# The read-back of Q's last quarter, issued ahead of one unit's rows of maxima on SyncE

## The chip, the cores and the metric

The kernel runs on the 8 cores of one Trainium2 chip. Every core executes the same program on its own share of the data, with no exchange between cores. The metric is the device time of the slowest core, in microseconds (us).

## The reference, cut to what matters

Two transformer layers work on `x` (2 x 1024 x 256) with a context of 77 tokens. The change lies in the first, a cross attention of 16 heads of 16 channels:

```python
Q = queries @ Wq + bq                       # queries = x
K = keys @ Wk + bk                          # keys = values = the 77 context tokens
V = values @ Wv + bv
scores = einsum('hbqd,hbkd->hbqk', Qh, Kh) / sqrt(16)
out = einsum('hbqk,hbkd->hbqd', softmax(scores), Vh)
x = merge_heads(out) + queries
```

Behind it come self attention over the 1024 tokens, a second cross attention and a feed-forward part. A core has one batch element; four cores share it, and each needs the first layer for all 1024 tokens, as they are the keys of the self attention.

## The kernel before, in words

`make_plan` (from L72 on) writes out by hand one list of steps, `PLAN`. Every engine walks through this one list and takes the steps that concern it, in the list's order. So the list sets the order on TensorE (PE), ScalarE (ACT), VectorE (DVE), GpSimd (POOL) and on SyncE (SP), which issues all DMAs. SP takes its steps strictly in order: a step that waits for a semaphore holds all later DMAs back.

The first attention runs in eight **units**, u = 0 to 7: a half of the tokens (512) times four of the 16 heads. Units 0 to 3 are the first 512 tokens, 4 to 7 the last 512. The "fourth unit" of the change is u = 3. The names of the steps:

- `q0 tb mc` projects Q for half `tb` of the tokens and half `mc` of the heads. ACT and DVE split the result in two parts (a rounded one and its rest), tile `parts`.
- `rq0` (a "restack") brings the parts into tile `QK`, in the layout that the scores need, by matmuls (L577). The last quarter, `q0 1 1`, goes another way: `store` writes its parts to DRAM (`q_rows`, three DMAs, L460), and `load` reads them back into `QK1`, the tile of the second 512 tokens (two DMAs, L448). Before it issues, `load` waits on SP until all three stores have landed (semaphore `stored1`), and for a zero fill of POOL. Only units 6 and 7 need this quarter (`LATE0 = 6`).
- `max0 u v` computes scores of unit u on PE (L603); DVE takes the row maxima (L871), and POOL splits them in two parts (tile `mp`).
- `rows0 u` transposes these maxima on PE (L628). DVE copies them to tile `mrow` (L879), and SP writes them by two small DMAs (L481, 8 KB each) into extra rows of `QK`, so that the next matmul subtracts the maximum by itself. `QK0` takes the rows of units 0 to 3.
- `s0 u n` computes the scores of one head with the maximum subtracted (L652). It waits until the two DMAs of `rows0 u` have landed. ACT takes the exponential (L797).
- `pv0 u` multiplies with the values (L687), and `out0 u` transposes the result (L632), which is then divided by its denominators.

In the pass for u the list has `s0 u 0`, `s0 u 1`, `pv0 u-1`, `s0 u 2`, `s0 u 3`, `rows0 u+2`, `max0 u+3` and `out0 u-1`. Two tiles of `max0 u+3` stand earlier, behind `s0 u 0`, except for u = 3, where all four stand behind `rows0 5`. These four, `max0 6`, are the first that read what `load` brings.

Of the kernel before, what the change touches and what calls it, by code (L numbers as in the profile page):

```python
# [38 lines left out]
TPB = BLK // P  # L39
# [32 lines left out]
def make_plan():  # L72
# [14 lines left out]
    def maxes0(u, tiles):  # L87
        return [("max0", u, v) for v in tiles] if u < UNITS0 else []
# [5 lines left out]
    plan = [("warm", "start", 8), ("k0", 0), ("warm", "q0", 3), ("q0", 0, 0), ("k0", 1), ("rk0", 0)]  # L94
# [5 lines left out]
    for u in range(UNITS0):  # L100

        between = 0 if u + 3 == LATE0 else 2
        plan += [("s0", u, 0)] + maxes0(u + 3, range(between)) + [("s0", u, 1)]
        plan += [("rq0", PAIRS + n) for n in {0: (0, 1), 1: ()}.get(u, ())]
        plan += [("store", "q0", 1, 1)] if u == 0 else [("pv0", u - 1)]
        plan += [("s0", u, 2), ("s0", u, 3)] + ([("t1", 0, 0), ("t1", 0, 1)] if u == last else [])
        plan += ([("rows0", u + 2)] if u + 2 < UNITS0 else []) + maxes0(u + 3, range(between, TPB))

        plan += [("x1", u - 2)] if u >= 2 and u != last - 2 else []
        plan += [("stats", 0, 0, TPB)] if u == last - 2 else []  # L110
        plan += [("out0", u - 1)] if u else []
        plan += [("rq0", PAIRS + n) for n in {0: (2, 3)}.get(u, ())]
        plan += {1: [("load", "q0", 1, 1)], 4: [("x1", 3)], 5: [("rstd", 0, 0, TPB), ("ones", 0)], 6: [("norm", 0, 0, TPB)]}.get(u, [])

    plan += [("x1", last - 1), ("pv0", last), ("q1", 0), ("k1", 0, 0), ("out0", last), ("x1", last), ("stats", 0, TPB, NT)]
    plan += [("rq1", 0), ("q1", 1), ("rk1", 0, 0), ("rk1", 0, 1), ("rstd", 0, TPB, NT)] + halves(0, (0, 1))
# [41 lines left out]


PLAN = make_plan()  # L160
SPLITS = ("k0", "q0", "k1", "q1")
SCORES = ("s0", "s1")
# [903 lines left out]
```

How the kernel before makes its waits and increments, by code:

```python
        @block.sync  # L413
# [24 lines left out]
            def load(w):  # L438
                _load, name, tb, mc = w
                rows = rows_of[name][mc * NHEAD:(mc + 1) * NHEAD, :, tb * BLK:(tb + 1) * BLK].rearrange("(n s) r t -> s r n t", s=2)
                sp.wait_ge(*stored_by(w[1:]))
                if name == "q0":
                    sp.wait_ge(pool_zeroed, ZEROED["QK1"])
                else:
                    sp.wait_ge(st_done, (tb + 1) * NQUAD * QUAD)
                for s in range(2):
                    dst = QK[tb][s * HALF:s * HALF + BANDS * HD, mc * PAIRS // KC:(mc + 1) * PAIRS // KC, :]
                    sp.dma_start(dst.bitcast(FP32), rows[s]).then_inc(loaded[f"{name}_{tb}_{mc}"], 16)
            for w in PLAN:
                kind = w[0]
                if kind == "store":
                    split, mc = w[1:], w[-1]
                    n, (t0, count) = SPLIT_NO[split], tokens_of(split)
                    dst = rows_of[w[1]][mc * NHEAD:(mc + 1) * NHEAD, :, t0:t0 + count]
                    for part in range(PARTS):
                        sp.wait_ge(*((high_ready, n + 1) if part == 0 else READ[split]))
                        for band in BANDS_OF[w[1][0]][part]:
                            sp.dma_start(dst[:, band * HD:(band + 1) * HD, :],
                                         parts[:, n % CHUNKS, part, 0:count].bitcast(FP32)).then_inc(stored[n % CHUNKS], 16)
# [37 lines left out]
        @block.tensor  # L499
# [188 lines left out]
                return ins  # L688
            pe.wait_ge(quiet_ready, 1)
            issued = 0
```

## Time and profile before

| | us |
|---|---|
| median of 3 runs (207.44 to 210.53) | 207.94 |
| the profiled execution | 209.83 |
| its span on the slowest core, core 3 | 207.7 |
| spans of the eight cores | 201.7 to 207.7 |
| PE busy on core 3, share of the span | 186.1, 90% |
| DVE and ACT busy, share of the span | 105.8 and 105.1, 51% each |

The profile is of one execution. Its span is from the first to the last instruction of a core; the execution's own time lies 2.1 us above the span of the slowest core. Times within the trace are counted from the start of each core's span. A row of the trace gives its start, its duration, and in brackets how long the engine had been idle and what ended that.

### The profile page before, as it was taken

Reading aid. Unit: us, or ns where it says so; the run is one execution under the profiler, and the core shown is the slowest. Engines: PE = TensorE matmul, PEld = TensorE weight load, DVE = VectorE, ACT = ScalarE, POOL = GpSimd, SP = SyncE. Lnnn points to the kernel's source line nnn. Section 1 sums busy time; section 2 is a strip of 40 time slices with the busy share of each in tenths; the row PEclk is TensorE's granted clock in tenths of the full one; section 3 lists DMA queues with packets and bytes.
Section 4 is the critical chain, followed back from the end, with each engine's and each line's share of the span. In section 5 each row is a group of like instructions: output and inputs, shape, how many; then the busy total and the mean of one; then the engine's idle time right before and its main releaser. Section 6 shows DMA issues by size and latency. Waiting matters only on the chain.

```text
span 207.7 us, 3258 instructions; the slowest of 8 cores (201.7 to 207.7 us)
## 1 busy us (share of the span) xinstructions
PE 186.1 (90%) x1032; PEld 108.6 (52%) x1032; DVE 105.8 (51%) x215; ACT 105.1 (51%) x194; POOL 28.6 (14%) x84
## 2 busy tenths in 40 slices
PE   7289989996998999887799999999999889898994
PEld 3047656654634557545464444443535466554883
DVE  3033576763565395575956776740212659454000
ACT  2013433764598559432277776778781128431510
POOL 8300111132235110001000010010000400004000
PEclk9955999998799999999999999999999999999999
DMA  6895000453000004543800640900000000000001
GB/s 159 176 363 194 0 3 7 151 106 62 3 8 11 0 3 116 131 69 140 150 6 2 197 160 3 279 27 2 3 0 3 0 0 0 0 3 0 0 0 51
DMA packets 8734, 13.44 MB, mean 65 GB/s; under 512 B 560, under 2 KB 4848, under 8 KB 8720
## 3 DMA queue, kind: packets, MB, share of 16 engines
q1 hardware_dynamic: 8720, 13.25, 23.9%
q8 instruction: 9, 0.15, 0.3%
q14 instruction: 5, 0.04, 0.1%
HBM read 10.39 MB, written 2.62 MB: 63 GB/s over the span
## 4 chain that ended last, share of the span: by engine, by line
PE 60%; DVE 13%; ACT 4%; DMA 3%; issue 2%; SPq 1%; POOL 1%; DVEq 0%; ACTq 0%; POOLq 0%
PE PV L687 11%; PE PS L505 10%; PE PS L648 8%; PE PS L620 6%; PE PS L510 5%; DVE na L870 4%; PE PS L566 3%; DMA QK<-q_rows 3%; PE PS L632 3%; PE PS L577 3%; PE PS L698 2%; PE PS L603 2%; PE PS L515 2%; PE PS L652 2%; DVE A L945 2%
## 5 line engine op out<-in xcount | busy, mean ns | idle before, releaser
L799 ACT ACTIVATE prob<-PS 128x512 f32<-128x512 f32 x64 | 36.5, 598 | 15.6 <-PE PS L648 13.5
L870 DVE TENSOR_REDUCE na<-PS 128x1 f32<-128x1024 f32 x24 | 28.9, 1222 | 10.9 <-PE PS L620 10.9
L687 PE MATMUL PV<-prob,Vst 128*32 128x256 f32 (+2 forms) x352 | 31.1, 429 | 1.3 <-DVE prob L844 0.9
L648 PE MATMUL PS<-Qh,QK 128*128 128x512 f32 x64 | 26.2, 443 | 0.0
L620 PE MATMUL PS<-QK,Qh 128*128 128x512 f32 x64 | 21.8, 424 | 3.9 <-DVE na L870 2.3
L797 ACT ACTIVATE prob<-PS 77x512 f32<-77x512 f32 x32 | 17.5, 588 | 6.7 <-PE PS L652 6.2
L728 ACT ACTIVATE parts<-PS,first 128x512 fp32r<-128x512 f32 (+2 forms) x12 | 7.1, 593 | 27.2 <-PE PS L505 27.1
L577 PE MATMUL PS<-parts,sel 128*128 128x512 f32 (+2 forms) x72 | 18.7, 394 | 0.5 <-DVE parts L827 0.5
L1000 POOL CAST mp<-na 128x8 fp32r<-128x8 f32 (+1 forms) x24 | 4.5, 188 | 99.0 <-issue 46.1
L698 PE MATMUL PS<-quiet 128*128 128x512 bf16 x60 | 17.1, 421 | 1.2 <-DVE quiet L902 1.2
L620 PEld LDWEIGHTS PS<-QK,Qh 128*128 128x128 f32 x64 | 11.4, 188 | 10.4 <-DVE na L870 5.3
L687 PEld LDWEIGHTS PV<-prob,Vst 128*32 128x32 f32 (+1 forms) x352 | 7.2, 108 | 16.6 <-issue 10.7
L648 PEld LDWEIGHTS PS<-Qh,QK 128*128 128x128 f32 x64 | 11.1, 188 | 9.1 <-issue 4.9
L827 DVE SCALAR_TENSOR_TENSOR parts<-PS,first,parts 128x512 fp32r<-128x512 f32 (+2 forms) x12 | 7.5, 629 | 16.2 <-ACT parts L728 16.2
L871 DVE TENSOR_REDUCE na<-PS 128x4 f32<-128x308 f32 x32 | 13.5, 468 | 2.6 <-PE PS L603 2.5
L577 PEld LDWEIGHTS PS<-parts,sel 128*128 128x128 f32 x72 | 12.3, 213 | 4.4 <-issue 1.7
L505 PE MATMUL PS<-xT,second 128*128 128x512 f32 x16 | 10.0, 756 | 4.5 <-DMA xT<-in_xT 4.5
L652 PE MATMUL PS<-QK,Kc 128*77 128x512 f32 x32 | 12.4, 449 | 0.4 <-DMA QK<-mrow 0.4
L603 PE MATMUL PS<-Kc,QK 128*128 128x154 f32 x64 | 10.8, 298 | 2.1 <-DMA QK<-q_rows 1.9
L603 PEld LDWEIGHTS PS<-Kc,QK 128*128 128x128 f32 x64 | 9.5, 207 | 4.6 <-issue 2.5
L888 DVE RECIPROCAL rden<-PS 128x16 f32<-128x16 f32 (+1 forms) x14 | 3.3, 237 | 16.7 <-PE PS L632 16.6
L978 POOL TENSOR_TENSOR rstd<-var,nexp 128x1 f32<-128x1 f32 (+1 forms) x6 | 4.3, 709 | 55.2 <-DVE var L940 55.2
(85 smaller groups left out, 253.2 us busy)
## 6 DMA issues: line engine op xcount, KB each, us to landing
k_rows<-parts SPq DMA_DIRECT2D x6, 256.0 KB
QK<-k_rows SPq DMA_DIRECT2D x4, 384.0 KB, 5.5
late<-in_late SPq DMA_DIRECT2D x5, 256.0 KB, 4.6
xT<-in_xT SPq DMA_DIRECT2D x2, 512.0 KB, 9.9
X<-in_x SPq DMA_DIRECT2D x2, 512.0 KB, 9.9
xT<-in_w SPq DMA_DIRECT2D x2, 512.0 KB, 5.8
normedT<-in_w SPq DMA_DIRECT2D x1, 1024.0 KB, 8.3
w_sa<-in_saw SPq DMA_DIRECT2D x1, 768.0 KB, 11.0
```

The costliest lines, as they stand in the source:

```text
L505: ins = mm(out, weight[:, k, columns], src[:, k, tokens], start=(k == 0), stop=(k == KC - 1))
L577: ins = mm(ps[:, j * count:(j + 1) * count], sel[:, first_pair + j, which, :], parts[:, n % CHUNKS, part, 0:count], start=(part == 0), sto ...
L603: ins = mm(ps[:, 2 * n * CTX:2 * (n + 1) * CTX], QK[t0 // TPB][:, pair + n, out], Kc[:, 2 * (pair + n) * CTX:2 * (pair + n + 1) * CTX], st ...
L620: ins = mm(ps[:, n * BLK:(n + 1) * BLK], Qh1[:, h % 2, pair, i * P:(i + 1) * P], QK[tb][:, pair, :], start=True, stop=True)
L648: return mm(ps.rearrange("p (s t) -> p s t", s=2), QK[kt // TPB][:, pair, kt % TPB * P:(kt % TPB + 1) * P], Qh1[:, :, pair, :], start=True ...
L652: return mm(ps[0:CTX, :], Kc[:, head * CTX:(head + 1) * CTX], QK[tb][:, head // 2, :], start=True, stop=True)
L687: ins = mm(out, weight, moving, start=(kt == 0), stop=(k != 1 or kt == KT - 1))
L698: mm(ST[:, SBANKS - 1, :], quiet[:, 0:P], quiet[:, :], start=True, stop=True)
L797: ins = act_fn(prob0[0:CTX, u % 2, n, :], ps[0:CTX, :], ACT.Exp, scale=SCALE)
L799: ins = act_fn(prob1[:, u % 2, 2 * n:2 * n + 2, :].rearrange("p h t -> p (h t)"), ps, ACT.Exp, scale=SCALE)
L870: return vec.tensor_reduce(dst[:, h % 2, h // 2, i:i + 1], ps, AX.X, ALU.max, negate=True)
L871: return vec.tensor_reduce(na[0][:, u % 2, :, :, i].rearrange("p s n -> p n s"), ps[:, 0:QUAD * CTX].rearrange("p (n s c) -> p n s c", n=2 ...
```

## The change

In the passes over u the entry with the load moves from the end of the pass for u = 1 to the end of the pass for u = 0. There it stands behind `rows0 2` and ahead of `rows0 3`. Nothing is added or removed.

```diff
         plan += [("rq0", PAIRS + n) for n in {0: (2, 3)}.get(u, ())]
-        plan += {1: [("load", "q0", 1, 1)], 4: [("x1", 3)], 5: [("rstd", 0, 0, TPB), ("ones", 0)], 6: [("norm", 0, 0, TPB)]}.get(u, [])
+        plan += {0: [("load", "q0", 1, 1)], 4: [("x1", 3)], 5: [("rstd", 0, 0, TPB), ("ones", 0)], 6: [("norm", 0, 0, TPB)]}.get(u, [])
```

The only queue whose order this moves is SP's. The piece of the difference on SP, from the rows of units 0 and 1 on: `L481` are the rows of maxima (two DMAs for each unit), `L460` the three stores of Q's last quarter, `L448` its two loads.

```order
 L481 DMA QK0<-mrow 2x8x128 x4
 L460 DMA q0_rows<-parts 8x16x512 x3
-L481 DMA QK0<-mrow 2x8x128 x4
+L481 DMA QK0<-mrow 2x8x128 x2
 L448 DMA QK1<-q0_rows 48x4x512 x2
+L481 DMA QK0<-mrow 2x8x128 x2
 L481 DMA QK1<-mrow 2x8x128 x8
```

The rows of units 2 and 3 stood together ahead of the loads; now those of unit 3 stand behind them, so the wait of the loads for the stores is one that the rows of unit 3 stand behind too. On PE the order is the same in both kernels. From the end of the pass for u = 2 (`rows0 4`, `max0 5`, `out0 1`) through that for u = 3 to the first score of unit 4 it is:

```order
L628 MATMUL PS<-second,mp0 32x128
L603 MATMUL PS<-Kc,QK1 128x154 x4
L632 MATMUL PS<-second,pvT 128x128 x4
L652 MATMUL PS<-QK0,Kc 77x512 x2
L687 MATMUL PV<-prob0,Vst0 32x512 x4
L652 MATMUL PS<-QK0,Kc 77x512 x2
L628 MATMUL PS<-second,mp0 32x128
L603 MATMUL PS<-Kc,QK1 128x154 x8
L632 MATMUL PS<-second,pvT 128x128 x4
L652 MATMUL PS<-QK1,Kc 77x512
```

The first `L652` pair is `s0 3 0` and `s0 3 1`, which wait for the rows of unit 3; the `L603 x8` are `max0 6`, which wait for the loads. Nothing moved here.

## Rows read from the trace of the kernel before

**Rows 1.** The page: busy time and share of each engine, core 3.

```profile
PE 186.1 (90%) x1032; PEld 108.6 (52%) x1032; DVE 105.8 (51%) x215; ACT 105.1 (51%) x194; POOL 28.6 (14%) x84
```

**Rows 2.** The chain that ended last, core 3, 41 to 51 us: start, us, what.

```profile
41.23 0.29 DVE mrow L879
...
41.53 0.60 SPq L481
...
42.91 0.38 SPq L448
...
43.34 6.66 DMA QK<-q_rows
```

**Rows 3.** PE's timeline, core 3: start, duration, engine, line, tiles, shapes, [idle before].

```profile
41.37 0.61 PE L632 MATMUL PS<-second,pvT 128*128 128x128 f32 x4
42.37 0.43 PE L652 MATMUL PS<-QK,Kc 128*77 128x512 f32 x1 [0.38 <-DMA QK<-mrow]
...
45.81 0.71 PE L652 MATMUL PS<-QK,Kc 128*77 128x512 f32 x2
...
47.97 0.27 PE L628 MATMUL PS<-second,mp 128*32 128x128 f32 x1
50.13 1.55 PE L603 MATMUL PS<-Kc,QK 128*128 128x154 f32 x8 [1.89 <-DMA QK<-q_rows]
...
52.19 0.77 PE L652 MATMUL PS<-QK,Kc 128*77 128x512 f32 x1
...
56.48 0.71 PE L652 MATMUL PS<-QK,Kc 128*77 128x512 f32 x2
```

**Rows 4.** SP's timeline, core 3, 30 to 62 us.

```profile
35.02 2.01 SPq L460 DMA_DIRECT2D q_rows<-parts  x3
37.55 5.23 SPq L481 DMA_DIRECT2D QK<-mrow  x4
42.91 0.87 SPq L448 DMA_DIRECT2D QK<-q_rows  x2
```

**Rows 5.** SP's timeline, core 3, 77 to 86 us.

```profile
77.54 2.23 SPq L460 DMA_DIRECT2D k_rows<-parts  x3
84.73 0.80 SPq L448 DMA_DIRECT2D QK<-k_rows  x2
```

**Rows 6.** Rows of unit 7: their issue on SP, their reader on PE, core 3.

```profile
59.33 1.26 SPq L481 DMA_DIRECT2D QK<-mrow  x2
...
62.40 0.70 PE L652 MATMUL PS<-QK,Kc 128*77 128x512 f32 x2
```

**Rows 7.** Windows, core 3: stretch, busy times, PE clock, DMA share, GB/s.

```profile
36.50:41.50 5.00, 5.00 (x35) 3.22 (x34) 3.48 (x9) 3.89 (x8) 0.78 (x4) 1.00 0.49 153
41.50:42.00 0.50, 0.48 (x5) 0.24 (x3) 0.18 (x2) 0.50 (x2) 0.00 (x0) 1.00 0.11 34
...
43.50:48.00 4.50, 4.50 (x32) 1.96 (x32) 2.22 (x7) 3.58 (x7) 2.18 (x8) 1.00 0.92 164
48.00:48.50 0.50, 0.24 (x2) 0.00 (x0) 0.15 (x1) 0.50 (x2) 0.29 (x1) 1.00 0.72 98
48.50:49.00 0.50, 0.00 (x0) 0.00 (x0) 0.12 (x1) 0.50 (x2) 0.00 (x0) 1.00 0.41 57
49.00:49.50 0.50, 0.00 (x0) 0.00 (x0) 0.00 (x0) 0.20 (x1) 0.00 (x0) 1.00 0.11 16
...
50.60:54.00 3.40, 3.40 (x16) 2.95 (x15) 2.91 (x8) 0.59 (x1) 0.99 (x5) 0.50 0.01 2
```

**Rows 8.** The same windows view on core 1.

```profile
46.80:50.20 3.40, 3.40 (x17) 1.59 (x15) 2.12 (x6) 1.19 (x2) 1.50 (x5) 0.50 0.01 2
50.20:53.60 3.40, 3.40 (x16) 2.55 (x13) 1.19 (x4) 1.67 (x3) 0.18 (x1) 0.50 0.01 2
```

**Rows 9.** PE's timeline, core 1.

```profile
46.82 0.78 PE L652 MATMUL PS<-QK,Kc 128*77 128x512 f32 x1
...
53.21 0.89 PE L652 MATMUL PS<-QK,Kc 128*77 128x512 f32 x2
```

## The prediction

> **What bounds the kernel now.** I read the page first: on core 3, the slowest, PE is busy for 90% of the span, and no other engine for more than about half of it [rows 1]. Most of what the chain of waits shows is PE's own work, so a change of order can only move the gaps of PE. The chain has one long piece that is no engine's work [rows 2]: the copy of the maxima of unit 3 at 41.23, their two DMAs on SP from 41.53 on, the loads of Q's last quarter from 42.91 on, and 6.66 us until the second load has landed, at 50.00. The reader is to see here that the loads were issued when SP was through with unit 3's rows, not when their data was there.
>
> Next comes PE's timeline around that place [rows 3]. PE has nothing left after the transpose of `rows0 5` at 47.97, and stands still for 1.89 us until `max0 6` starts at 50.13. That gap is what an earlier load can take away. It is on the chain, as all of PE's work from there on follows in order behind it. The second thing to see is what else waits for a DMA there: `s0 2 0`, at 42.37, waited 0.38 us for unit 2's rows. The third is that `s0 3 0` and its partner start at 45.81 with no wait: unit 3's rows, issued from 41.53 on, were there in time.
>
> **The change, step by step.** *When can the loads be issued now?* They have to wait for the three stores. The trace of before shows no such wait, as the stores had landed by 42.91. The nearest rows are those of the same step in the next layer: three stores from 77.54 on, and the loads behind them, which waited for the stores, at 84.73 [rows 5], so 7.19 us after the first store's issue. Q's stores begin at 35.02 [rows 4]; 35.02 + 7.19 = 42.21. A second row agrees. Unit 2's rows are issued right behind the stores (37.55), and `s0 2 0` gets them at 42.37 [rows 3, 4]. So the loads gain only 42.91 - 42.21 = **0.70 us**. They end at 50.00 - 0.70 = 49.30 in place of 50.00, if they take as long as before.
>
> *What do unit 3's rows pay?* They now stand on SP behind the loads. SP sits at the loads' wait until 42.21, issues the loads in 0.87 us [rows 4], and comes to the rows at about 43.14 in place of 41.53. The first price is thus 1.6 us later issue. By itself it is nearly hidden: unit 7's rows, with no large transfer ahead, were issued at 59.33 in 1.26 us, and their reader started at 62.40 without a wait [rows 6], which is at most 3.07 us from the first issue. 43.14 + 3.07 = 46.21, against the need at 45.81.
>
> The second price is the larger one. The rows' few kilobytes follow two large loads in the same queue. What that does is seen at unit 2: its rows were issued from 37.55 on and reached PE only at 42.37, 4.82 us later, where unit 7's took 3.07 at most; and they came 0.16 us behind 42.21, the moment at which I put the stores' landing. So small transfers behind large ones get through when the large ones are through. For unit 3's rows that gives, at the latest, 49.30 + 0.16 = 49.46. At the earliest they need not wait for the very last engine: the DMA share falls from 0.72 to 0.41 to 0.11 in the half microseconds from 48.0 on [rows 7], so half of the engines are done at about 48.5, or 47.8 with the loads 0.70 earlier. From there I add some 0.8 us for the rows' own transfer and its signal, an estimate from the stores' end, where the share had fallen to 0.11 in the stretch up to 42.00 and PE started at 42.37 [rows 3, 7], with as much again for the data: 48.6. I take the middle, **49.0**.
>
> *What follows on PE.* `s0 3 0` starts at 49.0 in place of 45.81, a new gap of some 3 us. From there to the end of `rows0 5` before was 47.97 + 0.27 - 45.81 = 2.43 us of work [rows 3], and it is all still to be done. `max0 6` then starts at 49.0 + 2.43 = 51.43, when its loads have long landed: the old gap is gone, and the place at which it stood is reached 51.43 - 50.13 = **1.30 us later** than before. With the bounds it is 48.6 + 2.43 - 50.13 = 0.90 and 49.46 + 2.43 - 50.13 = 1.76. Nothing behind this place has a gap that could give it back: rows of units 4 and 5 are issued behind those of unit 3, but their readers come over 3 us later too, so I cost them at nothing; if that cover is missing, it shows as a wait at `s0 4 0`. Moved with the loads is nothing else; on DVE, ACT and POOL the order stays.
>
> *The clock.* Before, the gap of 1.89 us was followed by a fall of PE's granted clock to half (1.2 GHz) from 50.6 to 54.0 on core 3 [rows 7]. From `s0 4 0` to `s0 5 0` it took 56.48 - 52.19 = 4.29 us there [rows 3]. On core 1 the clock stayed low from 46.8 to 53.6 [rows 8], and the same stretch took 53.21 - 46.82 = 6.39 us [rows 9], 2.10 more. The new gap is longer, so the clock will fall again. I take the loss to be the same as before (no change in the sum) and keep 2.10 for the range.
>
> **Where a rule speaks against this.** During the stores the DMA share was 0.49, during the loads 0.92 [rows 7]. The Trainium skill ("DMA: Bandwidth & Descriptors", sections "Queues, rings and completion order" and "Why a DMA increments its semaphore by 16 and not by 1") says that a transfer is split over at most 16 engines, their number given by the slowest dimension, that each engine takes descriptors in the order of its ring, and that completion is not first-in-first-out for one issuing engine. By that rule a store with 8 in its slowest dimension would use 8 engines, a load with 48 would use 16, which these shares agree with, and rows with 2 only two. By it the rows wait for two engines alone, and the time could come out anywhere between the rival below in which the rows are not held and my forecast; that the rows of unit 2 came with the stores does not decide it, since two engines of eight may end with the rest.
>
> **The rivals.** *The rows stay held and the clock stays low for longer* on a core that ends late, as on core 1: 1.30 + 2.10 = 3.40 us more, 211.3. For it: three us without work where 1.89 were enough before. Against it: part of the low stretch would fall into the gap, where it costs nothing.
>
> *The rows are not held*: they get through well before the loads' last engine ends, and the work of PE behind them is done when the loads land. `max0 6` starts 0.13 us behind the loads, as before (50.00 to 50.13), at 49.43, which is 0.70 us earlier than before: 207.2, and this side is **not slower**. It is decided by the landing of unit 3's rows: at 49.43 - 2.43 = 47.0 or earlier this rival holds in full, and up to 50.13 - 2.43 = 47.7 the change loses nothing. For it speaks that on core 3 the loads' engines end over more than a microsecond (0.72, 0.41, 0.11, [rows 7]), so that some are free early; against it, that unit 2's rows came no earlier than the stores. If the clock then did not fall at all, a further 0.85 us might go (4.29 against the 3.44 from `s0 2 0` at 42.37 to `s0 3 0` at 45.81 at the full clock, [rows 3]): 206.4.
>
> *The change doesn't do what it says*: the stores land no earlier than just before 42.91, so that the loads are not earlier at all. The rows then pay 1.76 + 0.70 = 2.46 us: 210.4. Rows 5 speak against it.
>
> **How the numbers follow.** The profiled execution took 209.83 us; with 1.30 it would be 211.13. It lies 1.89 above the median of 207.94, and the change is the same for either, so against the median I forecast 207.94 + 1.30 = **209.2** (its own range 208.8 to 209.7). Chances: this forecast 0.52, the longer low clock 0.18, the rows not held 0.17, no earlier load 0.08, anything else 0.05. For 8 times in 10 the range has to take in both sides: from 206.9, below the 207.2 of the rows that are not held, to 211.8, above the 211.3 of the low clock. Two per cent, about what a measurement of this kernel can tell from no change, is 4.2 us: 203.8 and 212.1. Only a long low clock together with a late load comes past the upper one, and nothing but a surprise past the lower one: faster 0.02, within 0.90, slower 0.08.
>
> **What would show it.** In the profile after, SP's loads stand some 7.2 us behind the first store's issue (7.9 before), and SP shows a wait for the stores. PE has a gap of 2.5 to 3.5 us ahead of `s0 3 0`, put down to the DMA into `QK` from `mrow`, and none ahead of `max0 6`. From the first store's issue, `max0 6` starts 16.4 us on (15.11 before). I am wrong if `s0 3 0` starts with a gap under 1.5 us, if the loads are not earlier, or if the clock stays high.

## The result, and the profile after

Over the runs beside each other the changed kernel takes 1.0115 times the time of the kernel before (95% interval 1.0058 to 1.0172), so some 2.4 us more (1.2 to 3.6). Its median is 211.63 us in 5 runs, one of which was disturbed and is left out of the ratio; before has 207.94. A second set of runs on another chip gave 1.0112 (1.0001 to 1.0223). The change makes the kernel slower, within the range of 206.9 to 211.8, by more than the 1.3 us of the likeliest case.

The page of the changed kernel, core 4 (now the slowest, span 208.6 us), answers to [rows 1]: the same work, a slightly smaller share.

```profile
PE 185.9 (89%) x1030; PEld 107.7 (52%) x1032; DVE 106.0 (51%) x215; ACT 105.2 (50%) x194; POOL 28.5 (14%) x84
```

SP's timeline of the changed kernel, core 4, answers to [rows 4]; below it the row of SP's own waits (what, us in total, times, longest).

```profile
31.74 1.99 SPq L460 DMA_DIRECT2D q_rows<-parts  x3
34.29 1.97 SPq L481 DMA_DIRECT2D QK<-mrow  x2
39.07 0.97 SPq L448 DMA_DIRECT2D QK<-q_rows  x2
40.09 21.50 SPq L481 DMA_DIRECT2D QK<-mrow  x10
```

```profile
SPq L448 <- DMA q_rows<-parts: 2.7, 1, 2.7
```

The loads now wait 2.7 us for the stores and are issued at 39.07 - 31.74 = 7.33 us after the first store; before it was 7.89. On the eight cores it is 6.90 to 7.33. Unit 3's rows come behind them, at 40.09. The chain of waits, in place of [rows 2], runs through these rows, and not through the loads any more:

```profile
40.09 0.62 SPq L481
40.71 0.04 issue
40.75 5.45 DMA QK<-mrow
46.20 0.14 issue
46.33 1.11 PE PS L652 x2
```

The second of two DMAs of 8 KB took 5.45 us to land. They came with the loads: the second of the two loads, issued at 39.5 on this core, took 6.5 us (the two loads' times to landing):

```profile
DMA to landing us min/median/max: 4.6/5.5/6.5
```

On the eight cores `s0 3 0` starts between 0.08 us ahead of that landing and 0.54 us behind it. PE's timeline on the same core, against [rows 3]:

```profile
42.67 0.61 PE L632 MATMUL PS<-second,pvT 128*128 128x128 f32 x4
46.33 1.11 PE L652 MATMUL PS<-QK,Kc 128*77 128x512 f32 x2 [3.05 <-DMA QK<-mrow]
47.37 1.94 PE L687 MATMUL PV<-prob,Vst 77*32 77x512 f32 x8
49.24 1.14 PE L652 MATMUL PS<-QK,Kc 128*77 128x512 f32 x2
50.17 0.42 PE L628 MATMUL PS<-second,mp 128*32 128x128 f32 x1
50.24 1.97 PE L603 MATMUL PS<-Kc,QK 128*128 128x154 f32 x8
...
57.50 0.70 PE L652 MATMUL PS<-QK,Kc 128*77 128x512 f32 x2
```

The gap of 1.89 us ahead of `max0 6` (`L603 x8`) is gone, and one of 3.05 us stands ahead of `s0 3 0` (`L652 x2` at 46.33). On the eight cores it is 2.94 to 3.45. The same matmuls behind it are slower than before: `pv0 2` takes 1.94 us where it took 1.06 at the full clock, in this row of the kernel before, core 3:

```profile
46.45 1.06 PE L687 MATMUL PV<-prob,Vst 77*32 77x512 f32 x8
```

The windows say why (stretch, busy times, granted clock, DMA share, GB/s), core 4 first, then core 6:

```profile
39.50:45.40 5.90, 3.69 (x25) 2.09 (x25) 3.01 (x9) 2.74 (x5) 2.91 (x10) 1.00 0.77 136
45.40:55.60 10.20, 9.27 (x39) 5.13 (x39) 3.62 (x9) 3.93 (x7) 1.61 (x6) 0.50 0.02 6
```

```profile
45.00:49.20 4.20, 1.79 (x11) 0.65 (x12) 0.39 (x1) 1.08 (x3) 1.39 (x5) 1.00 0.25 32
49.20:52.70 3.50, 3.50 (x16) 3.13 (x16) 2.10 (x6) 1.56 (x3) 0.19 (x1) 0.51 0.04 9
```

On core 4 the clock fell to half (1.2 GHz) within the gap and stayed there for 10.2 us. On core 6 it fell only after the gap and came back within 3.5 us. The same program thus lost very different amounts on different cores. That was so before, too: at this place the clock was low for 3.4 us on five cores, 6.8 on one and 10.2 on two, and in the changed kernel for 3.4 us on four, 6.8 on two and 10.2 on two.

For the comparisons below, one number for each kernel shows where PE stands behind the place: the start of `s0 5 0` (57.50 on core 4, 56.48 in [rows 3]), counted from the first store's issue on the same core. It is a difference of two rows of the timelines; lowest and highest of the eight cores:

| kernel | `s0 5 0`, us behind the first store | gap ahead of `s0 3 0` / of `max0 6` | ratio to before (95% interval) |
|---|---|---|---|
| before | 20.93 to 23.84 | none / 1.33 to 2.31 | 1 |
| changed | 22.24 to 25.76 | 2.94 to 3.45 / none | 1.0115 (1.0058 to 1.0172) |
| changed, second set | 22.50 to 26.93 | 2.35 to 3.50 / none | 1.0112 (1.0001 to 1.0223) |
| e1_wait_only | 21.54 to 24.74 | none / 1.97 to 2.73 | 1.0065 (1.0009 to 1.0121) |
| e2_half_ahead | 19.31 to 19.82, core 0 22.50 | 1.27 to 1.74 / none | 0.9938 (0.9889 to 0.9987) |
| e3_after_filled | 20.72 to 21.40 | 0.25 to 0.78, rest filled / none | 0.9969 (0.9933 to 1.0005) |
| e7_before_filled | 19.73 to 20.30 | none / filled | 0.9932 (0.9890 to 0.9975) |
| e5_act_rows | 19.06 to 25.39 | 2.89 to 3.35, one core 0.79 / none | none given |
| e4_split_before | 17.64 to 18.19 | none / none | 0.9811 (0.9722 to 0.9900) |

### The profile page after: what moved, and what is told of

Same layout as the page of the kernel before. It is cut to its first block, busy times and chain, and to the rows that moved or that the text cites. A ratio compares the mean times of both kernels' runs of the same rounds, so it can differ in the third digit from the quotient of the medians.

```text
span 208.6 us, 3256 instructions; the slowest of 8 cores (202.8 to 208.6 us)
## 1 busy us (share of the span) xinstructions
PE 185.9 (89%) x1030; PEld 107.7 (52%) x1032; DVE 106.0 (51%) x215; ACT 105.2 (50%) x194; POOL 28.5 (14%) x84
## 4 chain that ended last, share of the span: by engine, by line
PE 62%; DVE 13%; ACT 4%; issue 3%; DMA 3%; POOL 1%; SPq 0%; ACTq 0%; DVEq 0%; POOLq 0%
PE PV L687 13%; PE PS L505 9%; PE PS L648 8%; PE PS L620 6%; PE PS L510 5%; DVE na L870 4%; PE PS L566 3%; PE PS L652 3%; PE PS L632 3%; PE PS L577 3%; DMA QK<-mrow 3%; PE PS L603 3%; PE PS L515 2%; PE PS L698 2%; DVE A L945 2%
## 5 line engine op out<-in xcount | busy, mean ns | idle before, releaser
L687 PE MATMUL PV<-prob,Vst 128*32 128x256 f32 (+2 forms) x352 | 32.5, 446 | 1.3 <-DVE prob L844 0.9
L577 PE MATMUL PS<-parts,sel 128*128 128x512 f32 (+2 forms) x72 | 17.4, 373 | 0.5 <-DVE parts L827 0.5
L698 PE MATMUL PS<-quiet 128*128 128x512 bf16 x58 | 16.1, 412 | 1.4 <-DVE quiet L902 1.2
L652 PE MATMUL PS<-QK,Kc 128*77 128x512 f32 x32 | 13.3, 479 | 3.9 <-DMA QK<-mrow 3.9
L577 PEld LDWEIGHTS PS<-parts,sel 128*128 128x128 f32 x72 | 11.4, 198 | 4.3 <-issue 1.7
L505 PE MATMUL PS<-xT,second 128*128 128x512 f32 x16 | 9.5, 723 | 3.8 <-DMA xT<-in_xT 3.8
L879 DVE CAST mrow<-PS 32x128 fp32r<-32x128 f32 (+1 forms) x12 | 3.3, 276 | 15.9 <-PE PS L628 15.9
L603 PEld LDWEIGHTS PS<-Kc,QK 128*128 128x128 f32 x64 | 10.0, 216 | 2.7 <-DVE na L871 0.7
```

What stands on the lines that cost most here:

```text
L505: ins = mm(out, weight[:, k, columns], src[:, k, tokens], start=(k == 0), stop=(k == KC - 1))
L577: ins = mm(ps[:, j * count:(j + 1) * count], sel[:, first_pair + j, which, :], parts[:, n % CHUNKS, part, 0:count], start=(part == 0), sto ...
L603: ins = mm(ps[:, 2 * n * CTX:2 * (n + 1) * CTX], QK[t0 // TPB][:, pair + n, out], Kc[:, 2 * (pair + n) * CTX:2 * (pair + n + 1) * CTX], st ...
L652: return mm(ps[0:CTX, :], Kc[:, head * CTX:(head + 1) * CTX], QK[tb][:, head // 2, :], start=True, stop=True)
L687: ins = mm(out, weight, moving, start=(kt == 0), stop=(k != 1 or kt == KT - 1))
L698: mm(ST[:, SBANKS - 1, :], quiet[:, 0:P], quiet[:, :], start=True, stop=True)
```

## The experiments

**Is it the later issue, or the loads ahead?** In the changed kernel unit 3's rows are issued later, because SP waits for the stores first, and they stand behind the loads. The first experiment keeps only the wait (the edit is shown against the kernel before, shortened):

```diff
-        plan += {1: [("load", "q0", 1, 1)], 4: ...
+        plan += {0: [("hold", "q0", 1, 1)], 1: [("load", "q0", 1, 1)], 4: ...
+                elif kind == "hold":
+                    sp.wait_ge(*stored_by(w[1:]))
```

> SP waits for the stores ahead of unit 3's rows, as in the changed kernel, but the loads stay behind the rows. Queue theory (the rows are held by the loads that are ahead of them on the DMA engines): unit 3's rows are issued some 0.7 us later than before and get through at once; s0 3 0 starts with a gap under 0.5 us, max0 6 waits some 2.5 us for loads issued 0.6 us later than before; time 0.3 to 0.9 us above before. Rival (the rows come late because SP issues them late): s0 3 0 shows a gap of 2.5 to 3.5 us as in the changed kernel, and the time is 2 to 4 us above before.

SP's and PE's timelines of this kernel, core 5, the slowest, and the row of SP's wait for the stores:

```profile
31.78 1.99 SPq L460 DMA_DIRECT2D q_rows<-parts  x3
34.30 5.74 SPq L483 DMA_DIRECT2D QK<-mrow  x4
40.14 0.88 SPq L448 DMA_DIRECT2D QK<-q_rows  x2
```

```profile
42.13 0.61 PE L634 MATMUL PS<-second,pvT 128*128 128x128 f32 x4
42.50 0.71 PE L654 MATMUL PS<-QK,Kc 128*77 128x512 f32 x2
...
47.66 1.96 PE L605 MATMUL PS<-Kc,QK 128*128 128x154 f32 x8 [2.73 <-DMA QK<-q_rows]
```

```profile
SPq L483 <- DMA q_rows<-parts: 0.5, 1, 0.5
```

`s0 3 0` (42.50) follows `out0 1` without a gap, on every core. SP's wait by itself costs the rows nothing. It costs the loads: 8.36 us behind the first store here in place of 7.89, and `max0 6` waits longer. But the wait delays the rows by only 0.5 us here, while the changed kernel issues them 1.3 to 1.8 us later than before. So this run alone does not rule out the late issue. The rows of the changed kernel do: issued at 40.09 with nothing large ahead, they would reach PE at most 3.07 us later [rows 6], at 43.16, and PE was free for them at 46.33 - 3.05 = 43.28. By the same estimate a late issue alone would leave a gap of at most 0.5 us on any core, not 2.94 to 3.45. The time is 1.4 us above before (0.2 to 2.5), more than the 0.3 to 0.9 expected at its middle; on core 5 the slow matmuls (1.96 us for `max0 6`) show the low clock again.

**Half of the loads ahead.** One load issued ahead of unit 3's rows, the other behind them (against the kernel before, shortened):

```diff
-        plan += {1: [("load", "q0", 1, 1)], 4: ...
+        plan += {0: [("load", "q0", 1, 1, 0)], 1: [("load", "q0", 1, 1, 1)], 4: ...
...
-                for s in range(2):
+                for s in range(2) if len(w) == 4 else w[4:]:
```

> One of the two loads is issued ahead of unit 3's rows, the other behind them. Queue theory: the rows follow half the bytes, so the gap ahead of s0 3 0 is less than half of the changed kernel's (0 to 1.5 us in place of 3.0 to 3.4), max0 6 follows with no wait or one under 1 us; time within 1 us of before. Rival (late issue): the rows are issued only some 0.4 us earlier than in the changed kernel, so the gap stays at 2.5 to 3 us; time 1.5 to 3 us above before.

SP's and PE's timelines, core 3:

```profile
39.13 0.35 SPq L448 DMA_DIRECT2D QK<-q_rows  x1
39.53 1.26 SPq L481 DMA_DIRECT2D QK<-mrow  x2
40.89 0.40 SPq L448 DMA_DIRECT2D QK<-q_rows  x1
```

```profile
44.48 0.66 PE L652 MATMUL PS<-QK,Kc 128*77 128x512 f32 x2 [1.27 <-DMA QK<-mrow]
...
46.61 1.14 PE L603 MATMUL PS<-Kc,QK 128*128 128x154 f32 x8
```

The rows are issued 39.53 - 32.17 = 7.36 us behind the first store (at 32.17 on this core), a mere 1.0 us earlier than the 40.09 - 31.74 = 8.35 of the changed kernel, yet the gap shrinks from about 3.3 to about 1.5 us: 1.27 to 1.74, a little over the expected bound on most cores. From issue to reader it is 4.91 to 5.26 us on the eight cores here and 5.91 to 6.48 in the changed kernel. The gap shrinks with the bytes ahead of the rows. `max0 6` then finds its loads landed, and on seven of the eight cores the clock did not fall in this stretch. The kernel is slightly faster than before.

**The clock.** In the changed kernel, 11 matmuls on zeros fill the new gap. They are extra work and change no result:

```diff
+        plan += [("warm", "rows3", 11)] if u == 3 else []
         plan += [("s0", u, 0)] + maxes0(u + 3, range(between)) + ...
```

> The changed kernel with 11 matmuls on zeros put on PE ahead of s0 3 0, so that PE works through most of the new gap. They are extra work whose result is not used. Theory with the clock (part of the loss is the low clock behind the gap): the granted clock stays at 1.00 behind the gap on most cores, s0 3 0 to max0 6 takes 2.4 us in place of 3.9, and the time is 1 to 3 us below the changed kernel's, from 1.5 us below before to 0.5 above. Rival (the clock costs nothing that counts, all loss is the later place): the time stays 2 to 3 us above before.

PE's timeline and a window of this kernel, core 4:

```profile
43.65 2.55 PE L699 MATMUL PS<-quiet 128*128 128x512 bf16 x11
46.67 0.65 PE L653 MATMUL PS<-QK,Kc 128*77 128x512 f32 x2 [0.47 <-DMA QK<-mrow]
47.25 1.06 PE L688 MATMUL PV<-prob,Vst 77*32 77x512 f32 x8
...
48.80 1.14 PE L604 MATMUL PS<-Kc,QK 128*128 128x154 f32 x8
```

```profile
43.60:57.00 13.40, 12.74 (x80) 6.59 (x80) 6.82 (x21) 7.92 (x15) 3.91 (x14) 1.00 0.16 27
```

The rows land when they did (`s0 3 0` 46.67 - 32.81 = 13.86 us behind the first store, at 32.81 here; 13.74 to 14.59 in the changed kernel). The clock stays at 1.00 on all cores in this stretch, and `s0 3 0` to `max0 6` takes 2.13 us in place of 3.91. The ratio to before goes from 1.0115 to 0.9969 (two sets of runs): about 3.0 us of the changed kernel's time was the low clock behind its gap (an estimate; with the two intervals, some 1.6 to 4.4).

The kernel before gets the same treatment in its own gap, with 6 such matmuls ahead of `max0 6`. They wait for one exponential fewer than the kernel's other fillers, so that they can start within the gap:

```diff
...
+        plan += ([("warm", "max6", 6)] if u == 3 else []) + maxes0(u + 3, range(between, TPB))
...
-                        pe.wait_ge(exp_done, issued)
+                        pe.wait_ge(exp_done, issued - (w[1] == "max6"))
```

> The kernel before with 6 matmuls on zeros on PE ahead of max0 6, in the gap of 1.9 us, so that the clock stays up; they are extra work whose result is not used. It is the counterpart of the changed kernel with its gap filled, and the two together show the change without the clock. Theory of the prediction (the later place by itself costs 0.9 to 1.8 us): s0 5 0 starts 0.9 to 1.8 us earlier behind the first store's issue than in the filled changed kernel (20.7 to 21.4), at about 19.3 to 20.1; time 1 to 3 us below before. Rival (the whole difference is the clock): s0 5 0 comes within 0.4 us of the filled changed kernel's, and the times of the two agree.

PE's timeline, core 3:

```profile
46.27 1.47 PE L699 MATMUL PS<-quiet 128*128 128x512 bf16 x6 [0.54 <-ACT prob L798]
47.49 1.10 PE L604 MATMUL PS<-Kc,QK 128*128 128x154 f32 x8
```

The clock stays up on all cores in this stretch here too, and the ratio is 0.9932: 1.4 us of the time of before was the low clock (0.5 to 2.3). With the clock out of both kernels, `s0 5 0` starts at 19.86 us (median of the cores) before and 21.12 us in the changed kernel. That is the change by itself: 1.26 us later. The ratios of e3 and e7 would not show this alone, as their intervals overlap. The rest of the span shows it too: from the first store's issue to the end of a core's span it is 170.9 to 171.5 us in e7 and 172.0 to 172.6 in e3, 1.1 us more in the mean (171.2 and 172.3).

With the low clock left in, the same means are 173.7 us before, 175.3 in the changed kernel and 176.1 in its second set. Against the filled kernels the low clock thus cost 2.5 us before and 3.0 or 3.8 after, in the mean of the cores of one execution each.

**Is it SP's queue?** The changed kernel, with the two DMAs of unit 3's rows taken from SP (the first lines) and issued by ACT on its own queue (the last ones):

```diff
-                elif kind in ROWS:
+                elif kind in ROWS and w != ("rows0", 3):
...
+                elif w == ("rows0", 3):
+                    act.wait_ge(*READ[w])
+                    ...
+                        act.dma_start(QK[0][r, first_pair:first_pair + pairs, :].bitcast(FP32), ...)
```

> The changed kernel with the two DMAs of unit 3's rows issued by ACT on its own queue instead of SP; the loads stay where the change put them. Theory that the order in SP's queue holds the rows: on another queue they get through, s0 3 0 starts with a gap under 0.7 us, max0 6 waits about 1 us for loads that come 0.9 us earlier than before, the time is 0.5 to 3 us below before. Rival (the loads fill the DMA engines themselves, so that small transfers are late on any queue): the gap ahead of s0 3 0 stays over 2 us and the time is 1 to 3 us above before.

The issues on ACT and SP, and the reader on PE, core 0 and then core 7:

```profile
39.41 1.91 ACTq L796 DMA_DIRECT2D QK<-mrow  x2
39.94 1.07 SPq L448 DMA_DIRECT2D QK<-q_rows  x2
...
46.88 0.66 PE L652 MATMUL PS<-QK,Kc 128*77 128x512 f32 x2 [3.12 <-DMA QK<-mrow]
```

```profile
39.57 1.77 ACTq L796 DMA_DIRECT2D QK<-mrow  x2
40.13 2.14 SPq L448 DMA_DIRECT2D QK<-q_rows  x2
...
45.04 0.66 PE L652 MATMUL PS<-QK,Kc 128*77 128x512 f32 x2 [0.79 <-DMA QK<-mrow]
```

On core 0 and six others the gap stays at 2.89 to 3.35 us, although the rows are on another queue and the issue of the first of their two DMAs began 0.5 us before that of the loads. Both loads were through SP at 41.01, ahead of the second DMA of the rows on ACT (to 41.32). On core 7 SP needed until 42.27 for its two loads, ACT was through at 41.34, and the rows got past: 0.79. So it is not the order within SP's queue that holds the rows, as this theory had it; what was issued after the loads is late on either queue. Its times, 209.49 to 212.87 us in 4 runs, gave no ratio, so this experiment is read by its gaps.

Core 3 shows something else: behind a gap of 2.91 us the clock did not fall (PE's row, then the window):

```profile
49.25 0.66 PE L652 MATMUL PS<-QK,Kc 128*77 128x512 f32 x2 [2.91 <-DMA QK<-mrow]
```

```profile
49.25:54.00 4.75, 4.75 (x35) 2.96 (x39) 2.23 (x7) 3.20 (x6) 0.26 (x2) 1.00 0.03 5
```

The Trainium skill ("DMA: Bandwidth & Descriptors", section "Queues, rings and completion order") says that a DMA engine takes turns between the queues that it has work for. By that rule alone one would expect the rows on ACT's queue to pass a part of the loads; on seven cores the gap was about as long as with both on SP's queue (2.89 to 3.35 us against 2.94 to 3.45), and the measurement decides. Whether this order is kept in the DMA engines or ahead of them, no run here tells.

**A version that avoids both waits.** The load of the kernel before, at its old place behind the rows, is split by unit: the half that unit 6 needs first, then that of unit 7, each with a semaphore of its own (`pieces` is 2 for this load, `width` the half of its heads; the edit is shortened).

```diff
...
-                for s in range(2):
-                    dst = QK[tb][s * HALF:s * HALF + BANDS * HD, mc * PAIRS // KC:(mc + 1) * PAIRS // KC, :]
-                    sp.dma_start(dst.bitcast(FP32), rows[s]).then_inc(loaded[f"{name}_{tb}_{mc}"], 16)
...
+                for piece in range(pieces):
+                    done = loaded[f"{name}_{tb}_{mc}" + ("b" if piece else "")]
+                    for s in range(2):
+                        ...
+                        sp.dma_start(dst.bitcast(FP32), rows[s][:, piece * width:(piece + 1) * width, :]).then_inc(done, 16)
...
```

> The kernel before with the load split by unit: the half that unit 6 needs is issued first, that of unit 7 behind it, all four at the place of before, behind unit 3's rows. If the landing goes by the bytes ahead in the queue: the first half lands some 2.5 us earlier, max0 6 starts with no gap or one under 0.4 us, the clock stays up on most cores, and the time is 2 to 4 us below before. Rival (the landing is mostly a fixed delay behind the issue): max0 6 still waits over 1 us, and the time is less than 1 us below before.

The four loads on SP, the tile's time to landing, and PE's timeline, core 4:

```profile
40.58 1.78 SPq L453 DMA_DIRECT2D QK<-q_rows  x4
```

```profile
DMA to landing us min/median/max: 3.1/4.0/4.7
```

```profile
45.92 0.27 PE L633 MATMUL PS<-second,mp 128*32 128x128 f32 x1
45.94 1.13 PE L608 MATMUL PS<-Kc,QK 128*128 128x154 f32 x8
```

The four pieces land 3.1 to 4.7 us after their issue, where the second whole load of before took 6.66. `max0 6` follows `rows0 5` with no gap, the clock does not fall on any core in this stretch, and the ratio is 0.9811: 3.9 us faster than before (2.1 to 5.8, from 4 runs).

**The changed kernel again.**

> The changed kernel once more, on the chip and beside the runs of before that the other kernels here share. Forecast: ratio 1.005 to 1.02 to before; gap of about 3.3 us ahead of s0 3 0 on all cores; granted clock low for 3.4 to 10.2 us behind it, differently from core to core. If the low stretches of the first profile were a chance of that execution, they are as short as before's here and the ratio is under 1.005.

It reproduces: 1.0112, with gaps of 2.35 to 3.50 us. The window of its core 1 (again the clock is the third number from the right):

```profile
43.10:56.80 13.70, 12.88 (x51) 7.41 (x51) 4.81 (x12) 5.61 (x10) 1.50 (x5) 0.51 0.02 5
```

The low stretches were no chance of the first profile. Here they last from 3.4 us (core 4) to the 13.7 us of this window.

## Why the prediction was right, and where it was off

- **The loads gain less than one microsecond:** right. They come 0.56 to 0.99 us earlier behind the first store; 0.70 was forecast, from the stores and loads of the next layer [rows 5].
- **Unit 3's rows get through when the loads are through:** right in its outcome. `s0 3 0` started 13.74 to 14.59 us behind the first store; forecast was 49.0 - 35.02 = 13.98, with bounds of 13.58 and 14.44, and one core is past the later bound. The issue itself came 1.3 to 1.8 us later (1.6 forecast; the 43.14 of that step is 42.21 + 0.87 = 43.08, and nothing hangs on it), which leaves at most 0.5 us of gap; that the rest is the bytes ahead is shown by e2 and by the landing of the second load, with which the rows come. That it is the order within one queue, as I described it from unit 2's rows, is not: e5 held them on another queue as well. The rival in which the rows are not held did not come about on any core of the changed kernel.
- **The place is reached 1.30 us later:** right once the clock is taken out; e3 against e7 gives 1.26. That it came so close is in part luck, as two smaller misses cancel: from `s0 3 0` to `max0 6` it took 2.13 us at the full clock, where 2.43 was forecast, and `max0 6` of before stood 14.9 us behind the first store on the median core, not at core 3's 15.11.
- **"I take the loss to be the same as before (no change in the sum)":** this is the term that was set too low. By how much stays open: the ratios put the low clock at 1.4 us before (e7) and 3.0 after (e3), 1.6 more, with intervals that together allow some 0 to 3.3; the means of the traces give 0.5 more in the first set and 1.3 in the second. With the later place that is 1.6 to 2.9 us, against the measured 2.4 (1.2 to 3.6). `max0 6` on core 4 stood 50.24 - 31.74 = 18.50 us behind the first store, where 16.4 was forecast; on the other cores it was 16.11 to 18.31, and with the clock held up (e3) 15.79 to 16.46. The rival with the longer low clock, at 3.4 us and a chance of 0.18, named the mechanism; the result lies between it and the forecast. The argument that part of the low stretch would fall into the gap was true on core 4, but small: the gap ended 0.9 us after the clock fell (45.4 to 46.33), and 9.3 us of work lay behind it.
- **The likeliest time:** 209.2, with its own range of 208.8 to 209.7, was passed: the ratio gives 210.3, the median is 211.63. The median lies 0.2 us below the upper end of the wide range, which had been set by the rival with the low clock.
- **No cost further on:** right. Rows of units 4 and 5 caused no wait.

## What to carry to other kernels

In this kernel a small transfer that a matmul waits for did badly behind a large one, on its own queue and, on seven of eight cores, on another; an earlier issue of the large one is worth only the time by which it really becomes ready. Splitting a load by what needs it first took the whole wait away, where moving the load only changed the place of the wait. And a gap of PE can cost more than its length: filling it, or ending it earlier, also kept the clock up here, and by the ratios that was worth 1.4 us behind a gap of about 1.9 and 3.0 us behind one of about 3.3.

## What the runs showed of the hardware that was not expected

- The rows on ACT's queue were as late as those on SP's on seven of eight cores (2.89 to 3.35 us of gap), and early on the one core where their issue was through before that of the second load (0.79).
- One program's low stretches of the clock behind the same gap of about 3 us lasted from 3.4 to 13.7 us on the cores of one execution. Behind gaps of 1.27 to 1.69 us (e2, cores 1 to 7) there was none, while before, 1.33 us on core 4 was followed by one of 3.4 us. Behind one of 2.91 us (e5, core 3) there was none either. The length of the gap alone did not decide it.
